# Double-width splits and sums on VectorE, and weight chunks loaded a step ahead

### What is the reference?

```python
x: (4, 1024, 512) f32        # 4 batches, hidden 2048, 384 shared + 128 expert outputs
def layer0(x, indices, fc1_w, fc1_b, fc2_w, fc2_b, experts_w, experts_b):
    h = gelu(einsum('bnd,hd->bnh', x, fc1_w) + fc1_b)
    shared = einsum('bnh,sh->bns', h, fc2_w) + fc2_b
    expert = einsum('bnh,bph->bnp', h, experts_w[indices]) + experts_b[indices][:, None]
    return concatenate([shared, expert], -1)
def layer1(hidden, W1, b1, v, type):
    scores = einsum('bsa,a->bs', tanh(hidden @ W1 + b1), v)
    p = softmax(where(mask(type), scores[:, None, :], -1e30))    # prefix, postfix or all but own
    return einsum('bjl,bld->bjd', p, hidden) / count(mask)
x = x + layer0(x, ...)
x = x + layer1(x, ...)
```

### What was edited?

The splits of the hidden tiles, of x in the loop and of x1 (the first layer's result) cover two 128x512 tiles in one instruction. The sums T1 to T4 of hidden tiles and of x go from GpSimd to VectorE, two tiles at a time. The blocks of `xch`/`xcl` that hold hidden splits are now four double tiles (B22, T3, B21, T4) for all seven sweeps. Part of the next x's splits and the last transposes of a batch go into the first slots of the next pass. In the first batch the chunks of the second-layer weights are loaded at the end of a step and split in the middle of the next one. VectorE adds the stored rows.

```diff
-HS_BLOCKS = (B11, T1)
-HS_MOVES = 4
+HS_BLOCKS = (B22, T3, B21, T4)
+STEPS = PAIRS // 2
...
-FIRST_EX = {(p, 2): p - 1 for p in range(1, PAIRS)}
-FIRST_EX[(3, 1)] = 7
+FIRST_EX = {(k + 2, 1): k for k in range(6)}
+FIRST_EX[(3, 2)], FIRST_EX[(4, 2)] = 7, 6
...
+SLOT_X = {0: [("xc", T3)], 1: [("xc", B21)], 2: [("xs", T4)], 3: [("xc", T4)]}
+SLOT_U = {0: [("score",), ("xn", 0)], 1: [("xn", 1)], 2: [("xn", 2)], 3: [("xn", 3)]}
...
+SLOT_T1 = {7 * k + 9: k for k in range(QUADS - 1)}
+SLOT_H = {25: 0, 26: 1, 27: 2}
...
-POOL_ROWS = {18 + c: c for c in range(CH)}
+ROWS = {20 + c: c for c in range(CH)}
...
+SW_SIDE = {1: [("t", 1, 3)], 4: [("t", 2, 0)], 5: [("t", 2, 1)], 6: [("t", 2, 2), ("evac", P1)], 7: [("t", 2, 3)],
+           8: [("t", 3, 0)], 9: [("t", 3, 1)], 10: [("evac", P5)], 11: [("t", 3, 2)], 12: [("t", 3, 3)], 13: [("t", 4, 0)],
+           14: [("evac", P6)], 15: [("t", 4, 1)], 16: [("t", 4, 2)], 17: [("t", 4, 3)], 18: [("evac", P3)], 19: [("x1", 0)],
+           22: [("evac", P7)], 23: [("x1", 1)], 26: [("evac", P2)]}
+SW_X = {10: [("xc", B11)], 18: [("xs", T1)], 20: [("xc", T1)], 21: [("xs", T2)], 24: [("xc", T2)], 27: [("xc", B22), ("xs", T3)]}
...
# SyncE, first batch
-                if p == 1:
-                    load_ex(0, 0)
-                if p == 2:
-                    load_ex(0, 7)
...
                     if n % 2 == 0 and p > 0:
                         put_w1(p + 1, 1)
-                        if p > 1:
-                            put_ex(0, p - 2)
-                            load_ex(0, p - 1)
-                        if p == 4:
-                            put_ex(0, 7)
...
                     put_w1(p + 1, 2)
                     put_w1(p + 1, 3)
+
+                if p > 1:
+                    put_ex(0, p - 2)
+                if 0 < p < 7:
+                    load_ex(0, p - 1)
+                if p == 1:
+                    load_ex(0, 7)
+                if p == 3:
+                    put_ex(0, 7)
+                    load_ex(0, 6)
+                if p == 4:
+                    put_ex(0, 6)
...
# GpSimd: sum_h, sum_x and the add of the stored rows are gone
-                nc.gpsimd.tensor_tensor(h[:, p, to, :], h[:, p, a, :], h[:, p, c, :], ALU.subtract).then_inc(tsum, 1)
...
-                nc.gpsimd.tensor_tensor(xl[k][to], xl[k][a], xl[k][c], ALU.subtract).then_inc(xsum, 1)
...
# TensorE, a unit of a sweep
+                d = s * STEPS + p // 2
+                at = HS_BLOCKS[d % 4]
                 pe.wait_ge(w_in[slot], 16 * ((b - 1) * (TILES // RING) + n // RING + 1))
-                pe.wait_ge(hslo, splits_of_h(b, s * PAIRS + p))
+                if p % 2 == 0:
+                    pe.wait_ge(hslo, splits_of_h(b, d))
...
# ScalarE, the split of two hidden tiles
+                    act.wait_ge(fc2_done, fc2s(b, 2 * d - 7, 1))
+                hi(xch[:, at, :, :], h[:, 2 * k:2 * k + 2, H_OF[s], :]).then_inc(hshi, 1)
...
# VectorE
+            def split_h2(b, d):
+                s, k, at = d // STEPS, d % STEPS, HS_BLOCKS[d % 4]
+                dve.wait_ge(hshi, splits_of_h(b, d))
+                lo(xcl[:, at, :, :], h[:, 2 * k:2 * k + 2, H_OF[s], :], xch[:, at, :, :]).then_inc(hslo, 1)
+
+            def sum_h(b, kind, k):
+
+                if kind == 1:
+                    dve.wait_ge(gelu_done, gelus(b, 2 * k + 1, 2))
+                else:
+                    dve.wait_ge(tsum, sums_of_h(b, kind - 1, k))
+
+                    dve.wait_ge(hslo, splits_of_h(b, STEPS * {2: P5, 3: P1, 4: P6}[kind] + k))
+                if kind == 4:
+                    dve.wait_ge(gelu_done, gelus(b, 2 * k + 1, 3))
+                to, a, c = {1: (H12, H12, H11), 2: (H12, H22, H12), 3: (H11, H12, H11), 4: (H12, H21, H12)}[kind]
+                ps = slice(2 * k, 2 * k + 2)
+                nc.vector.tensor_tensor(h[:, ps, to, :], h[:, ps, a, :], h[:, ps, c, :], ALU.subtract).then_inc(tsum, 1)
...
+                    if s in ROWS:
+                        c = ROWS[s]
+                        wait_used(dve, b, "p", ("pool", c))
+                        nc.vector.tensor_tensor(xnhf[:, c, :], xnhf[:, c, :], xnl[:, c, :].bitcast(f32),
+                                                ALU.add).then_inc(row_sum, 1)
```

More of the change, by code:

```diff
@@ L96 @@
-FIRST_EX[(3, 1)] = 7
+FIRST_XC = {5: [("xc", B11), ("xs", T1)], 6: [("xc", T1)], 7: [("xs", T2)], 8: [("xc", T2)], 9: [("xc", B22)], 10: [("xs", T3)],
+            11: [("xc", T3)], 12: [("xc", B21)], 13: [("xs", T4)], 14: [("xc", T4)]}
+FIRST_EX = {(k + 2, 1): k for k in range(6)}
+FIRST_EX[(3, 2)], FIRST_EX[(4, 2)] = 7, 6
 FIRST_EX_ORDER = [k for _, k in sorted(FIRST_EX.items())]
 FIRST_P = {(6, 0): [("W1",)]}
[L101 to L104, removed]
@@ L121 @@
-POOL_T = {**{(1, p): ("t2", p) for p in range(8)}, **{(2, 2 * p + 1): ("t3", p) for p in range(4)},
-          **{(3, 2 * p): ("t3", 4 + p) for p in range(4)}, **{(4, 3 + p): ("t4", p) for p in range(5)},
-          **{(5, p): ("t4", 5 + p) for p in range(3)}}
+SLOT_X = {0: [("xc", T3)], 1: [("xc", B21)], 2: [("xs", T4)], 3: [("xc", T4)]}
+SLOT_U = {0: [("score",), ("xn", 0)], 1: [("xn", 1)], 2: [("xn", 2)], 3: [("xn", 3)]}
+SLOT = {2: [("x1", 0)], 3: [("x1", 1)], 5: [("attn",)], 6: [("xn", 0), ("xn", 1)], 7: [("score",), ("xn", 2)], 8: [("xn", 3)],
+        9: [("stats",)], 11: [("mT",)],
+        13: [("bc", 0), ("bc", 1), ("expE",), ("expB",), ("expM",), ("scan",), ("expPW", 0)], 15: [("sums",), ("total",)],
+        16: [("den",)], 18: [("rd", 0, BC), ("rd", BC, CH), ("expPW", 1)], **{19 + c: [("pool", c)] for c in range(CH)}}
@@ new lines @@
+SLOT_EX = {2 * k + 4: k for k in range(PAIRS)}
+SLOT_T1 = {7 * k + 9: k for k in range(QUADS - 1)}
+SLOT_H = {25: 0, 26: 1, 27: 2}
+POOL_SLOT = {0: [("masks",)], 3: [("ex", 0)], 5: [("ex", 1)], 7: [("ex", 2)], 9: [("ex", 3)], 11: [("sums1",), ("ex", 4)],
+             13: [("ex", 5)], 14: [("sums2",)], 15: [("ex", 6)], 17: [("ex", 7)]}
+ROWS = {20 + c: c for c in range(CH)}
[3 more added lines that the diff above has]
+           22: [("evac", P7)], 23: [("x1", 1)], 26: [("evac", P2)]}
@@ new lines @@
+SW_X = {10: [("xc", B11)], 18: [("xs", T1)], 20: [("xc", T1)], 21: [("xs", T2)], 24: [("xc", T2)], 27: [("xc", B22), ("xs", T3)]}
+SW_MID = {(6, 5): [("attn",)]}
+SW_LAST = {(6, 2): [("attn",)], (6, 4): [("score",), ("xn", 0)], (6, 5): [("xn", 1)], (6, 6): [("xn", 2)], (6, 7): [("xn", 3)]}
+END_MID, END_LAST = [("attn",)], [("attn",), ("score",), ("xn", 0), ("xn", 1), ("xn", 2), ("xn", 3)]
+T_ORDER = [t[1:] for t in [("t", 1, k) for k in range(QUADS - 1)] + [t for _, ts in sorted(SW_SIDE.items()) for t in ts] if t[0] == "t"]
@@ L168, in job_table @@
         for s in range(QUADS * BLOCKS):
-            for task in SLOT.get(s, []):
-                if task[0] in BANK:
-                    add((b, "p", task), n % 4)
+            jobs = [(b - 1, "u", task) for task in (SLOT_U.get(s, []) if b > 1 else [])]
+            for key in jobs + [(b, "p", task) for task in SLOT.get(s, [])]:
+                if key[2][0] in BANK:
+                    add(key, n % 4)
                     n += 1
@@ L174, in job_table @@
             for p in range(PAIRS):
-                for task in SW_PE.get((s, p), []):
+                for task in (SW_LAST if b == NB - 1 else SW_MID).get((s, p), []):
                     add((b, "u", task), n % 4)
@@ L226, in x1_ready, with splits_of_x, sums_of_x, sums_of_h @@
     return ysums(a, {(0, 0): 3, (0, 1): 4, (1, 0): 5, (1, 1): 6}[t, oc // 2], oc % 2)
[L229 to L239, removed]
+def splits_of_x(b, x_, k=0):
+    return (HEAD_SPLITS.index((x_, k)) if b == 0 else NX + (b - 1) * BLOCKS + LOOP_SPLITS.index(x_)) + 1
+def sums_of_x(b, x_):
+    return (b - 1) * len(LOOP_SUMS) + LOOP_SUMS.index(x_) + 1
+def sums_of_h(b, kind, k):
+    return (b - 1) * 16 + T_ORDER.index((kind, k)) + 1
+def splits_of_x1(T, oc):
+    return 2 * T + (max(oc, 1) if T == 2 * NB - 1 else oc // 2 + 1)
 def chunks(j, k):
@@ L343, in build @@
         xnhf, xnlf = over("xnh", "stageh", [P, CH, TT]), over("xnl", "stagel", [P, CH, TT])
[L344 removed]
+        xl = [(xnhf if j < 2 else xnlf)[:, CT + 2 * (j % 2):CT + 2 * (j % 2) + 2, :] for j in range(4)]
         w1raw = [xnhf[:, 4 + 2 * i:6 + 2 * i, :].rearrange("p a (j n) -> p (a j) n", j=2) for i in range(2)]
@@ L379, in build @@
         xr_in, xhead_in = [sem(f"xr_in{i}") for i in range(4)], [sem(f"xhead_in{i}") for i in range(4)]
-        xl_in = [[sem(f"xl_in{k}{j}") for j in range(4)] for k in range(KH)]
+        xl_in = [sem(f"xl_in{j}") for j in range(4)]
         xres_in = [sem(f"xres_in{i}") for i in range(2 * OC)]
@@ L457, in one_of, with x1_split @@
             return ap[bass.ds(b, 1)]
[L459 to L464, removed]
+        def x1_split(b, place, t):
+            if place == "p" and b == NB:
+                return x1he, x1le, range(OC)
+            return x1h[t], x1l[t], X1_AT if t else range(OC)
         block = ctx.enter_context(nc.Block())
@@ L512, in load_ex @@
```

(196 more changed lines are left out.)

156 lines of the change are left out of this document (39 added, 117 removed).

### What did one profiled run look like?

One profiled execution on the slowest core, in us unless ns is written; L12 is line 12 of the kernel. 1 busy time (PEld: TensorE's weight loads), 2 busy tenths in 40 slices (PEclk: granted clock), 3 DMA queues, 4 the chain that ended last, 5 costly groups with the idle time before them and its releaser, 6 DMA issues.

```text
span 866.1 us, 10646 instructions
## 1 busy us (share of the span) xinstructions
PE 763.7 (88%) x3330; PEld 600.9 (69%) x3330; DVE 536.3 (62%) x751; ACT 433.5 (50%) x740; POOL 369.7 (43%) x448
## 2 busy tenths in 40 slices
PE   8838788889999999877999999876999999999997
PEld 6626566667787787655887778654888778775875
DVE  6714444446546544899845553699946453499666
ACT  6614444444445764434645763533646573443565
POOL 3233222205324442699112643499404344299202
PEclk9959899999999999999999999999999999999999
DMA  6946678587847788845565788954555878765612
GB/s 204 312 153 225 224 233 282 177 273 244 273 135 255 238 296 255 278 123 148 170 183 184 252 284 272 318 149 145 172 154 178 273 260 265 209 214 170 182 37 98
DMA packets 142152, 183.98 MB, mean 212 GB/s; under 512 B 11393, under 2 KB 96913, under 8 KB 142097
## 3 DMA queue, kind: packets, MB, share of 16 engines
q1 hardware_dynamic: 141936, 183.28, 65.8%
q0 software_dynamic: 160, 0.01, 0.0%
HBM read 130.82 MB, written 52.43 MB: 212 GB/s over the span
## 4 chain that ended last, share of the span: by engine, by line
PE 50%; DVE 20%; DMA 11%; issue 7%; ACT 5%; SPq 3%; POOL 3%; POOLq 0%; ACTq 0%; DVEq 0%
DVE xcl L1620 13%; PE j L949 5%; PE j L947 5%; PE j L948 5%; PE hA L947 4%; PE hF L947 4%; DMA w1c<-w1s 4%; PE hA L949 4%; PE hA L948 4%; PE hF L948 4%; PE hF L949 3%; DMA exS<-in_fc_w 3%; PE y L947 2%; PE y L948 2%; PE y L949 2%
## 5 line engine op out<-in xcount | busy, mean ns | idle before, releaser
L781 POOL TENSOR_TENSOR h<-h 128x512 f32<-128x512 f32 x96 | 151.0, 1598 | 61.5 <-ACT h L1324 35.5
L1620 DVE TENSOR_TENSOR xcl<-h,xch 128x512 fp32r<-128x512 f32 x96 | 126.0, 1359 | 19.6 <-ACT xch L1230 19.5
L947 PE MATMUL hA<-xch,w1c 128*128 128x512 f32 x192 | 82.3, 429 | 62.4 <-ACT gb L1230 39.3
L949 PE MATMUL j<-xch,w1c 128*128 128x512 f32 x268 | 105.1, 392 | 0.0
L947 PE MATMUL j<-xch,w1c 128*128 128x512 f32 x268 | 104.9, 392 | 0.0
L948 PE MATMUL j<-xcl,w1c 128*128 128x512 f32 x268 | 104.7, 391 | 0.0
L1230 ACT ACTIVATE xch<-h 128x512 fp32r<-128x512 f32 x96 | 59.1, 629 | 82.9 <-PE j L949 80.2
L947 PEld LDWEIGHTS hA<-xch,w1c 128*128 128x128 f32 x192 | 37.2, 194 | 86.8 <-issue 73.6
L947 PE MATMUL hF<-xch,w1c 128*128 128x512 f32 x178 | 74.8, 420 | 22.4 <-DVE xcl L1620 12.8
L756 POOL TENSOR_TENSOR exS<-exS 128x128 f32<-128x128 f32 x32 | 15.7, 492 | 180.4 <-DMA exS<-in_experts_w 150.0
L949 PE MATMUL hA<-xch,w1c 128*128 128x512 f32 x192 | 78.4, 408 | 0.0
(11 more groups left out here) (341 smaller groups left out, 1745.3 us busy)
## 6 DMA issues: line engine op xcount, KB each, us to landing
w1c<-w1s SPq DMA_DIRECT2D x168, 256.0 KB, 4.5
w1c<-exs SPq DMA_DIRECT2D x120, 256.0 KB, 2.8
exs<-exo SPq DMA_DIRECT2D x32, 640.0 KB, 5.1
w1c<-w2k SPq DMA_DIRECT2D x48, 256.0 KB, 3.0
x1T<-in_x SPq DMA_DIRECT2D x36, 256.0 KB, 5.0
w1s<-w1c SPq DMA_DIRECT2D x8, 768.0 KB, 3.4
out_x<-stageh SPq DMA_DIRECT2D x24, 256.0 KB, 4.0
exS<-in_fc_w SPq DMA_DIRECT2D x40, 128.0 KB, 4.4
```

Source lines behind the costliest of these rows:

```text
L781: nc.gpsimd.tensor_tensor(h[:, p, to, :], h[:, p, a, :], h[:, p, c, :], ALU.subtract).then_inc(tsum, 1)
L947: nc.tensor.matmul(ps, ah, bh, start=first, stop=False, skip_group_check=onto)
L949: return nc.tensor.matmul(ps, al, bh, start=False, stop=last, skip_group_check=onto)
L1620: return nc.vector.tensor_tensor(out_, in_, hi_.bitcast(f32), ALU.subtract)
```

### What were the times without the change?

| what | value |
| --- | --- |
| time, median of 3 | 871.94 us |
| the profiled execution | 867.84 us |
| its span | 866.1 us |
| TensorE busy | 763.7 us (88%) |
| VectorE busy | 536.3 us (62%) |
| ScalarE busy | 433.5 us (50%) |
| GpSimd busy | 369.7 us (43%) |
| DMA | 183.98 MB, mean 212 GB/s |
| chain that ended last | PE 50%, DVE 20%, DMA 11%, issue 7% |

### What did the forecast say?

TensorE was taken to bound the fused loop, except where second-layer sweeps wait for splits. From 872 us, 54 for the sweeps and 25 for the first batch came off: 793 us, range 775 to 820.

### Did it help?

Run time went down by 12.0%.

The changed kernel takes 766.81 us (median of 4 runs, 764.73 to 768.51) against 871.15 us before in the same series: the ratio is 0.8797, 95% interval 0.8762 to 0.8831, or 104.3 us less. It is faster than the whole of the forecast range.

What follows compares the result with a forecast made beforehand.

Steps and rivals of the forecast that it cites:

- The first batch: First batch: splitting each chunk half a step later covers its load's landing, gaining 25 of TensorE's 39 us behind ScalarE's `gb`.
- The slots of the first layer: First-layer slots in the loop: the sum 872 - 54 - 25 held no gain for them.
- The sweeps: Second-layer sweeps in the loop: 20 us back in each of the first two passes, 14 in the last, 54 us.
- My price of the loss: Two 40 us windows of one pass: TensorE 126 matmuls short, at 0.207 us each, 26 us lost.
- Company: Sweeps: a 128x512 split into `xcl` took 1359 ns with GpSimd subtracting, against 765 for splits into `hr`.
- Width: Sweeps: half as many VectorE splits, each twice as wide, at 1.2 us: twice 765 ns less one start.
- VectorE's load: Sweeps: VectorE's splits, sums, x operations and evacuations take about 65 us against TensorE's 70, so it fits narrowly.
- The slower side: Sweeps: dependent sums in line make TensorE wait 2 us per double step, 168 us added, about 960 us; slower 0.03.
- The adds of the stored rows: The last rows' adds on VectorE, 24 x 0.7 us, fall where it has idle time.

### Why was the prediction right in direction and short in size?

The main cause of the outcome is the new order of the work, more than the engine of the sums; their width gave nothing that a run shows. The new order of the weight chunks in the first batch, put alone into the kernel before, took it from 870.3 to 838.4 us. Everything but the engine of the sums (the changed kernel with the sums of hidden tiles and x left on GpSimd) took 781.1 us. Giving VectorE those sums brought the last 14.3 us, to 766.8. The order in which one counts matters: moving the same sums (and the adds of the stored rows) first, into the old order, brought 40.7 us (829.5 us). I take the reason to be that splits ran at most four units ahead there, so that slow ones reached TensorE; no run changed that lead alone.

I forecast 793 us. Two terms of that sum failed. The first batch, put at 25 us, gave 37.6. The slots of the first layer in the loop, put at nothing, gave 13.7 us over the three passes. The rest of the loop gave 51.8 against the 54 forecast.

- **First batch: the mechanism was right, its size was too small.** I forecast that splitting each chunk half a step later covers the landing of its load, and took 25 of the 39 us that TensorE waited for ScalarE, because DMA was busy there. It gave 37.6 us from the start to the first product of the loop, and alone 31.9 on the time. DMA took the denser steps: from 58 to 150 us of the changed kernel it was 89% busy at 299 GB/s, against 68% and 226 GB/s from 58 to 185 us before. The caution had no row behind it that showed DMA too full for them. The wait for ScalarE fell by 26.6 us, from 39.3 to 12.7. I had also priced the waits alone. The mean granted clock of the first batch rose from 0.90 to 0.96 (17 us at the lower level, 1.2 GHz, instead of 48), and the same matmuls took 183.3 busy us instead of 191.2. With the chunk order alone they took 181.9 us, at 0.96 too, and the wait was 16.4 us, so both parts come with the chunk order.
- **The sweeps: size nearly right, reason half right.** I forecast 54 us for the three passes, all of it in the sweeps, from splits that run alone at twice the width. The loop gave 65.5 us with the slots of the first layer, 51.8 without. My price of the loss, 26 us in 80 from 0.207 us a matmul, was too high: full-width matmuls start 0.227 us apart, so the 260 in those 80 us fill 59 and left about 21 empty (my estimate). That the 20 I took back came close is partly luck. In the first pass, the stretch from the last pooled rows to the next attention job fell from 122.0 to 100.6 us. Company, GpSimd's subtractions running beside VectorE's, was real in price: a single split took 1359 ns beside GpSimd's sums and 693 ns when only the sums (and the adds of the stored rows) had moved. But that move alone made a pass 10 to 13 us shorter, and in the new order it was worth 5.2 us a pass (181.6 us with the sums back on GpSimd, 176.4 without). By elimination the rest is order and lead: splits that start in the last slots of the first layer, the next x needed later, four double tiles in all seven sweeps. Which of these counts most I did not separate.
- **Width: the part of the reason that was wrong.** I named fewer, wider instructions as a cause beside company. With every wide one cut into two the kernel took 767.8 us and its passes 176.4 and 176.7 us, against 766.8 and 176.4 with the wide ones. I had priced a wide one at 1.2 us and a single one at 0.765, a saving of 0.33 us a pair. Back to back, a pair of single ones takes 1.20 us and a wide one 1.13.
- **The slots of the first layer: the term that was missing.** I counted no gain there, and the 21 slots from the attention job to the last pooled rows took 75.8 us in the first pass instead of 80.2, and in all three passes 13.7 us less. With the loop's chunks back in their old slots the kernel took 774.9 us, those slots took 77.9 in the first pass, and TensorE waited for tile loads again. In the list of SyncE, which issues the transfers, the store of a chunk waits for VectorE's split and stands ahead of tile loads; that this makes them late is my reading and not shown, since SyncE waited as long at these stores in the changed kernel (63.5 us from 200 to 600 us, against 58.8 with the old slots). I had read the first batch's version of this and not looked for it in the loop. What gave the other half of the gain stays open; the move of the sums into the old order, by itself, took the 21 slots to 78.6 us in the first pass.
- **VectorE's load: right.** I summed 65 us of work for the sweeps against 70 of TensorE; the 80 us around the sweeps after the change hold 66.8 us of VectorE. The 70 was too low: at 0.227 us apart, 336 full-width matmuls take 76 us, and my 0.207 came from a window with short transposes in it.
- **The slower side did not come.** I priced a wait of 2 us per double step (two units of a sweep) for dependent sums in line; TensorE's waits for `xcl` sum to 1.2 us in the whole run. The adds of the stored rows were free, as forecast: with them back on GpSimd the kernel took 765.9 us.

The turns that the two engines take are what the Trainium skill, SBUF — State Buffer, section "SBUF: two separate sides", states: VectorE with two inputs in SBUF and GpSimd share a port pair, and the one that comes second waits for the whole instruction of the other. The trace of the kernel with the sums back on GpSimd, double width, agrees: wide splits and wide sums, kept busy, ran in step at 3.36 and 3.35 us each. A wide GpSimd sum that met no VectorE instruction took 2.39 us in the same run:

```profile
378.56 2.39 POOL L810 TENSOR_TENSOR stageh<-stagel,stageh 128x1024 f32<-128x1024 f32 x1
```

One behind the other, that sum and a wide split (1.13 us from start to start) would take 3.52 us (my estimate), within 0.2 us of a turn.

That width is worth little follows also from the Trainium skill, VectorE: DVE Perf Modes, its section on the TRN2 errata, which gives 58 cycles plus one per element at 0.96 GHz, so by that section of the Trainium skill an estimate of 594 ns for 512 elements and 1127 for 1024. The starts in these traces, 0.60 and 1.13 to 1.14 us apart, agree; the lengths shown, 0.69 and 1.22 us, are some 0.1 us longer.

### What carries over to other kernels?

Where engines run lists in order, look first for a task that waits for a load or a split and stands ahead of work that TensorE needs: moving the loads and splits of eight weight chunks by about half a step gave 31.9 us here, without a change to what any instruction computes. Price a wait of TensorE with its clock: the matmuls of that stage ran 7.9 us faster once the waits had shrunk. When two remedies act on one wait, price each both first and last: the same sums were worth 40.7 us moved first and 14.3 moved last. Making instructions wider saved 0.07 us for two tiles here, and nothing of it reached the end; where VectorE is the limit this was not tried.

### What did the runs show of the hardware that I had not expected?

GpSimd and VectorE subtractions on SBUF tiles do not slow each other by a share but take turns: with both lists full, four wide splits took 13.43 us and nine wide sums 30.13 us, 3.36 and 3.35 us each, while a wide split alone took 1.25 us and a wide sum alone 2.39. VectorE operations that read one input from TensorE's output bank took 0.74 us in the middle of those sums, as without them. DMA kept TensorE supplied without a wait at a share of 0.98 and 328 GB/s in the first 20 us of the sweeps, well above the 212 GB/s mean of the kernel before. Full-width matmuls start 0.227 us apart while each is shown 0.39 us long, so short gaps between them hide under the modelled ends: the waits listed for a stage understate what it lost. In the kernel before, TensorE's waits for `xcl` sum to 26.9 us over three passes, while the sweeps of one pass alone lost about 21 by the estimate above.
